# An opening reordered: early rows, held-back weight loads, weight magnitudes on ScalarE

### Which function is being tuned?

```python
# layer 0: layer norm, then a row made from the sequence's condition
out = (input - mean) * rsqrt(var + 1e-5) * weight + bias
out = out + tanh(convInfo @ lin_w.T + lin_b)[:, None, :]
x = out * weight + bias
# layer 1: RMS norm scaled by the condition, quantized feed-forward
h = x * ((cond @ norm_w.T + 1.0)[:, None, :] * rsqrt(mean(x * x) + 1e-6))
val, gate = split(h @ up_w.T)                    # up_w: 4096 x 512
h = val * gelu(gate)
h = round(h * 127 / max|h|) / (127 / max|h|)     # per token
wq = clip(round(down_w / mean|down_w|), -1, 1) * mean|down_w|
x = x + h @ wq.T                                 # down_w: 512 x 2048
# layer 2 (generated adapter) and layer 3 (attention, SwiGLU) follow
```

### Which lines change?

The layer-norm statistics of tile 0 are taken first on VectorE, the rows are finished next, and the copy of the feature results out of PSUM comes after them. SyncE loads up block 0 and the second tile, then waits for the first shift before it requests up blocks 1 to 3 and the down parts. ScalarE splits block 1 right after it has requested the shifts (before: after the square of tile 0), and block 2 before tile 0 starts. The four magnitude sums move from VectorE to ScalarE (Abs with an accumulated sum), which writes the magnitudes themselves into `down_q`, overwritten later. TensorE's sum over the partitions, the mean and the rounding move behind up block 1 of tile 1. An unused identity in bf16 is dropped.

```diff
 @block.sync
-        for j in range(2):
-            sp.dma_start(up_raw[:, j, :, :, :], a["up_t"][j, :, :, :, :]).then_inc(g.landed[j], 16)
-        load_x(Tile(0, 1))
-        for j in range(2, J):
+        for j in range(J):
+            if j == 1:
+                load_x(Tile(0, 1))
+                sp.wait_ge(s_shift[0], 16)
             sp.dma_start(up_raw[:, j, :, :, :], a["up_t"][j, :, :, :, :]).then_inc(g.landed[j], 16)
         for k in range(2):
             load_down(k, g.parts[k])
 @block.scalar
+        def magnitude(k):
+            part = slice(k * Q // C, (k + 1) * Q // C)
+            act.wait_ge(g.parts[k], 16)
+            nc.scalar.activation(g.down_q[:, part, :].rearrange("p q d -> p (q d)"),
+                                 down_raw[k % 2][:, :, :].rearrange("p q d -> p (q d)"), ACT.Abs,
+                                 accum_out=w_sum[:, k:k + 1]).then_inc(s_wsum, 1)
 ...
-            if t.i == 0:
-                weights_hi(2)
             gelu_block(t, 0)
 ...
-            if t.i == -1:
-                weights_hi(1)
             if t.i == 0:
                 weights_hi(3)
             gelu_block(t, 1)
 ...
+            if t.i in (0, 1):
+                magnitude(2 * t.i)
+            if t.i == 1:
+                magnitude(3)
             gen_out(t, 1)
             gelu_block(t, 2)
 ...
                 done.then_inc(s["h_hi"], 1)
+            if t.i == -1:
+                weights_hi(2)
+            if t.i == 0:
+                magnitude(1)
             gen_out(t, 2)
 ...
         weights_hi(0)
         act.wait_ge(s_rows_stored, 16)
         for t in range(2):
             act.dma_start(shift[t][:, :], g.row_dram[0, t, :].unsqueeze(0).to_broadcast([P, D]))\
                 .then_inc(s_shift[t], 16)
+        weights_hi(1)
         run(body, -1)
 @block.vector
             if t.i == 0:
-                magnitude(0)
-                magnitude(1)
                 weights_lo(2)
 ...
-                if t.i == 1:
-                    mean()
-                    dve.wait_ge(s_wq, 4)
-                nc.vector.tensor_tensor(qt[:, 2:3], qt[:, 1:2], g.mean_w[:, 2:3], ALU.mult).then_inc(s["deq"], 1)
+                if t.i != 1:
+                    dequantize(p)
 ...
-            if t.i == 1:
-                ternary(0)
             multiply(t, 0)
             if t.i == 0:
                 weights_lo(3)
+            multiply(t, 1)
             if t.i == 1:
+                mean()
+                dve.wait_ge(s_wq, 4)
+                dequantize(p)
+                ternary(0)
                 ternary(1)
-            multiply(t, 1)
-            if t.i == 0:
-                magnitude(2)
-            if t.i == 1:
-                ternary(2)
             multiply(t, 2)
             if n.exists:
                 h_lower(n)
-            if t.i == 0:
-                magnitude(3)
             if t.i == 1:
+                ternary(2)
                 ternary(3)
             fill()
             multiply(t, 3)
 
         first_tile = Tile(0, 0)
+        token_stats(first_tile)
         rows_first()
-        conditions()
-        token_stats(first_tile)
         wait(dve, s["stats"], first_tile, 1, 1)
         nc.vector.bn_aggr(stats[0][:, 6:8], stats[0][:, 0:6]).then_inc(s["meanvar"], 1)
         rows_last()
         layer_norm(first_tile)
+        conditions()
         weights_lo(0)
+        h_lower(first_tile)
         weights_lo(1)
-        h_lower(first_tile)
         run(body)
 @block.tensor
             up(t, 0)
             generate(t, 0)
+            up(t, 1)
+            generate(t, 1)
             if t.i == 1:
                 pe.wait_ge(s_wsum, C)
                 pe.wait_ge(s_const, 4)
                 nc.tensor.matmul(gen_bank[:, 0:C], ones[:, :], w_sum[:, 0:C], start=True, stop=True)\
                     .then_inc(s_wtotal, 1)
-            up(t, 1)
-            generate(t, 1)
             up(t, 2)
```

More of the change, by code:

```diff
@@ L157, in build @@
     g.ident = keep("ident", [P, P])
-    g.ident_bf = keep("ident_bf", [P, P], BF16)
     g.cond_f = keep("cond_f", [P, 5 * C, NT])
@@ L206, in phase_a @@
     h_q = sb("h_q", [P, FF], BF16)
-    ones = Plan(nc, sb.at, "a_early")("ones", [P, P])
     hq_t = sb("hq_t", [P, Q, P], BF16)
     x0 = [sb(f"x0_{i}", [P, D]) for i in range(LOOP)]
+    ones = Plan(nc, sb.at - D * 4, "a_early")("ones", [P, P])
     h_hi = [sb(f"h_hi{i}", [P, C, P], F32R) for i in range(2)]
@@ L349, in _ @@
                                 base=0, pattern=[[-1, P]], channel_multiplier=1).then_inc(s_ident, 1)
-        pool.wait_ge(s_ident, 1)
-        nc.gpsimd.tensor_copy(g.ident_bf[:, :], g.ident[:, :]).then_inc(s_ident, 1)
         pool.wait_ge(s_w2, 16)
@@ L483, in raw @@
             return down_raw[k % 2][:, :, :].rearrange("p q d -> p (q d)")
[L485 to L488, removed]
         def mean():
@@ L550, in residual, with dequantize @@
                                                x0[p.slot(LOOP)][:, :], ALU.mult, ALU.add).then_inc(s["x1"], 1)
+        def dequantize(p):
+            qt = quant[p.slot(LOOP)]
+            nc.vector.tensor_tensor(qt[:, 2:3], qt[:, 1:2], g.mean_w[:, 2:3], ALU.mult).then_inc(s["deq"], 1)
         def body(t, fill=lambda: None):
@@ L713, in _ @@
         features()
-        pe.wait_ge(s_ident, 2)
+        pe.wait_ge(s_ident, 1)
+        pe.wait_ge(s_feature_ready, 1)
         transpose_x(Tile(0, 0))
```

### What did one profiled run look like?

The page is one execution under the profiler, slowest core; times in us unless marked ns, Lnnn a source line. Parts: engine busy times, 40 slices in busy tenths (PEclk is TensorE's granted clock), DMA queues, the critical chain, the costliest instruction groups (busy, mean ns, idle before and its releaser), DMA issues.

```text
span 2824.6 us, 37824 instructions
## 1 busy us (share of the span) xinstructions
PE 2714.0 (96%) x13777; PEld 2067.3 (73%) x13808; DVE 1227.7 (43%) x2035; ACT 1037.2 (37%) x1979; POOL 709.8 (25%) x698
## 2 busy tenths in 40 slices
PE   4899999999999979999999997999999999999998
PEld 3667667676777757777777775888888888888887
DVE  4743433434444456776677664322222222222222
ACT  3122222222222156666666655433232323232221
POOL 1121111211112144444444432212121211111112
PEclk7999999999999989999999998999999999999999
DMA  6366565665654231112111112312121121221221
GB/s 247 94 168 149 150 167 150 163 154 149 168 149 94 73 107 57 56 58 72 56 56 56 63 65 100 97 53 68 52 68 61 60 76 58 66 75 45 80 77 45
DMA packets 293245, 268.45 MB, mean 95 GB/s; under 512 B 210352, under 2 KB 210352, under 8 KB 291184
## 3 DMA queue, kind: packets, MB, share of 16 engines
q1 hardware_dynamic: 292704, 265.82, 32.3%
q10 hardware_dynamic: 400, 0.72, 0.1%
HBM read 207.57 MB, written 42.14 MB: 88 GB/s over the span
## 4 chain that ended last, share of the span: by engine, by line
PE 82%; issue 7%; POOL 3%; DVE 3%; DMA 2%; ACT 2%; SPq 0%; POOLq 0%; DVEq 0%; ACTq 0%
PE bank L136 24%; PE bank L138 23%; PE bank L137 23%; PE bank L689 4%; PE bank L677 3%; PE bank L1104 2%; POOL b_prob L868 2%; PE bank L1142 1%; PE bank L1179 1%; DMA c_d_raw<-in_out_t 1%; POOL b_x_bu L878 1%; ACT b_prob_t L919 1%; PE bank L1601 0%; DMA a_hq_t<-a_h_q 0%; POOL b_x L893 0%
## 5 line engine op out<-in xcount | busy, mean ns | idle before, releaser
L136 PE MATMUL bank<-a_up_hi,a_h_hi 128*128 128x512 f32 x1024 | 414.1, 404 | 9.2 <-DVE a_h_lo L540 3.7
L136 PE MATMUL bank<-c_u_hi,c_w_hi 128*128 128x512 f32 x1024 | 403.7, 394 | 0.1
L138 PE MATMUL bank<-c_u_hi,c_w_lo 128*128 128x512 f32 x1024 | 401.2, 392 | 0.0
L137 PE MATMUL bank<-c_u_lo,c_w_hi 128*128 128x512 f32 x1024 | 401.1, 392 | 0.0
L138 PE MATMUL bank<-a_up_hi,a_h_lo 128*128 128x512 f32 x1024 | 400.4, 391 | 0.0
L137 PE MATMUL bank<-a_up_lo,a_h_hi 128*128 128x512 f32 x1024 | 400.1, 391 | 0.0
L1502 DVE TENSOR_TENSOR c_prod<-bank,c_prod 128x512 f32<-128x512 f32 x128 | 88.5, 691 | 643.5 <-PE bank L138 643.5
L1384 POOL TENSOR_TENSOR c_d_lo<-c_d_raw,c_d_hi 128x512 fp32r<-128x512 f32 x128 | 164.5, 1285 | 779.9 <-ACT c_d_hi L1428 779.9
L522 DVE TENSOR_TENSOR a_hidden<-bank,a_hidden 128x512 f32<-128x512 f32 x128 | 88.4, 691 | 488.5 <-PE bank L138 488.5
L136 PEld LDWEIGHTS bank<-a_up_hi,a_h_hi 128*128 128x128 f32 x1024 | 192.8, 188 | 90.1 <-issue 42.4
L1425 ACT ACTIVATE c_prod<-bank 128x512 f32<-128x512 f32 x128 | 76.5, 598 | 432.8 <-PE bank L138 431.8
(11 more groups left out here) (188 smaller groups left out, 4624.6 us busy)
## 6 DMA issues: line engine op xcount, KB each, us to landing
a_ring<-in_gen_t SPq DMA_DIRECT2D x128, 512.0 KB, 3.5
c_d_raw<-in_out_t SPq DMA_DIRECT2D x128, 256.0 KB, 2.8
gen_dram<-a_stage SPq DMA_DIRECT2D x128, 128.0 KB, 3.9
a_x<-in_x SPq DMA_DIRECT2D x32, 256.0 KB, 4.7
a_raw_up_raw<-in_up_t SPq DMA_DIRECT2D x4, 2048.0 KB, 19.8
x_dram<-a_x SPq DMA_DIRECT2D x32, 256.0 KB, 2.8
b_first_adapter<-gen_dram SPq DMA_DIRECT2D x16, 512.0 KB, 3.6
b_adapter<-gen_dram SPq DMA_DIRECT2D x16, 512.0 KB, 3.6
```

The costliest lines, as they stand in the source:

```text
L136: nc.tensor.matmul(out, a[0], b[0], start=first, stop=False)
L137: nc.tensor.matmul(out, a[0], b[1], start=False, stop=False)
L138: return nc.tensor.matmul(out, a[1], b[0], start=False, stop=last)
```

### How fast was the old version?

| | value |
|---|---|
| time before, median of 3 runs | 2826.7 us (2826.07 to 2828.16) |
| the profiled execution | 2826.47 us, its span 2824.6 us |
| mean granted TensorE clock | 0.983 |
| TensorE matmul busy | 2714.0 us (96%) |
| VectorE busy | 1227.7 us (43%) |
| ScalarE busy | 1037.2 us (37%) |
| GpSimd busy | 709.8 us (25%) |

### What did the forecast say?

TensorE, busy nearly without a gap from 130 us, was taken as the bound; only an earlier handover counts. First up and down products each 7 us earlier gave 2826.7 to 2819.5 us, range 2816.0 to 2823.0.

### Did it help?

Change in run time: -0.26%.

The changed kernel took 2818.86 us (median of 10 runs, 2816.05 to 2821.45), the kernel before 2826.2 us on the same chip in the same session (10 runs, 2822.86 to 2832.96). The ratio is 0.9974, with a 95% interval of 0.9965 to 0.9984: 7.3 us less, with an interval of about 4.5 to 9.9 us. The profiled execution has a span of 2819.0 us against 2824.6.

The account below looks back on a forecast made before the run.

Parts of the forecast that it names:

- The tail of the sum: Tile 1: last sums on ScalarE at about 84 us, then rounding (15 us), product pair, low part; down product at about 103.5.
- ScalarE still splits up block 0 before it requests the shifts: Opening, ScalarE: shift requests wait for block 0's split, go out at about 21.5 us and land at about 25.5.
- 3.7 us for block 1's low part: Opening, before the first up product: block 1's low half no longer stands between transpose and product, 3.7 us of wait.
- the distance between the two dates stays about 60 us: From first up product to first down product: unchanged at about 60 us, so an opening 7 us earlier gains about 7.
- the relief of VectorE by the sums: Tiles 0 and 1: VectorE loses four sums, not all on its path, since it waits for ScalarE's splits anyway.
- The strongest way to the other side: Held-back blocks land later and Abs costs table loads around each sum: 2829 us; slower by over 0.2% had chance 0.03.

### Why was the prediction right in its sum, and where its steps were wrong?

**What came true.** The prediction was 2819.5 us, and 2818.86 was measured. Its basis was that the change counts by how much earlier the opening hands TensorE over, at the first down product. That held: this product started at 103.69 us (predicted about 103.5, before 110.44), and from the start of tile 2 to the end the two kernels need 2708.9 and 2709.3 us. The tail of the sum held too: the last magnitude sum was expected at about 84 us and the down product 19.5 us behind it, and they came at 84.5 and 19.2 us. But on the way to 84 us two errors of about 4 us cancel: the first up product came 3.6 us earlier than predicted, and the stretch from it to the last sum was 45.1 us instead of 41. So the agreement within a microsecond is in part luck.

**The main cause** is the order on VectorE. It used to wait for TensorE's feature products before it finished the layer-0 rows, which were done at 25.33 us; now they are done at 12.98 us. They go to DRAM and come back as shift, and tile 0 can't be completed without it. With only VectorE's old opening order put back in the changed kernel, the first down product came at 111.24 us and the ratio to the kernel before was 1.0000 (0.9991 to 1.0009): nothing of the gain was left. (In that kernel the up blocks 1 to 3 were still requested only behind the first shift; the old order without this hold-back, or the early rows alone in the kernel before, were not run.) With only the opening changed and the magnitude sums left on VectorE, the first down product came at 104.08 us and the ratio was 0.9979 (0.9968 to 0.9989), as much as the whole change gives.

**The first step that failed: "ScalarE still splits up block 0 before it requests the shifts."** The requests were predicted for 21.5 us, after the split. They went out at 18.95 us, 1.07 us into an activation that ran from 17.88 to 21.5 us: a DMA request of ScalarE's own queue did not wait for the activation ahead of it, but only for the store of the rows. The shift was used at 22.5 us instead of 25.5, and blocks 1 to 3 were requested at 22.41 instead of 25.5. Block 1 landed 7.5 us later (8 estimated), so that tile 0 was squared at 33.44 us instead of 37, and the first up product started at 39.42 us instead of the predicted 43.

**A term that came out for another reason: 3.7 us for block 1's low part.** The prediction took TensorE's whole wait of 3.7 us ahead of the first up product for the low part of block 1, and let it vanish. The wait shrank to 2.4 us only: VectorE's low parts of tile 0 used to start 1.3 us late behind that work (49.14 us, ScalarE's high parts being done at 47.8), and now start with no delay (38.24). The other 2.5 us came from ScalarE, which before split block 1 between the square and the scaling of tile 0: the scaling started 3.4 us after the square's end, now 0.9 us. The prediction counted that split ahead of the square and not its absence behind it. From the square's start to the first up product it was 9.8 us before and is 6.0 now, 3.8 us less: the predicted 3.7, by luck.

**The next: "the distance between the two dates stays about 60 us."** It was 60.1 us before and is 64.3 us now. This took back what the first error had given. Before, the low part of block 1 (4.4 us on VectorE) stood ahead of the first up product; now it stands behind it, and VectorE still has to do it before tile 1's statistics. The prediction counted its leaving the path as a gain and left out its return. With the sums left on VectorE the distance was even 65.2 us, so the sums do not explain the growth. A fairer date for VectorE's chain is the end of that low part: 49.2 us before, 43.7 after, 5.5 us earlier.

**Too low: the relief of VectorE by the sums.** The prediction said that the sums were not all on its path. In tile 0 they nearly were: from the end of block 1's low part to the end of block 3's it was 21.4 us with the sums on VectorE and 17.9 us without them, 3.6 us for two sums of 4.4 us in all. But tile 1 took it all back. The last two sums stood on ScalarE behind tile 2's square and scaling, ended at 84.5 us, and TensorE waited 4.8 us for them; the mean started at 85.2 us, against 77.5 with the sums on VectorE. The move nets 0.4 us at the first down product in one pair of kernels and 1.0 us in the other (the kernel before with the sums alone moved, ratio 0.9996, 0.9986 to 1.0005); both are within the scatter of single traces. With the last two sums put just ahead of tile 2's square, the product came 2.25 us earlier (ratio 0.9957, 0.9943 to 0.9970, which overlaps the changed kernel's), and a shorter wait for a GELU behind the sums took their place.

**No effect seen: the hold-back of the loads.** With up blocks 1 to 3 and the down parts requested at once, and not behind the first shift, the first up product started at 39.02 us instead of 39.42 and the ratio was 0.9968 (0.9957 to 0.9978). The shift came later, at 31.7 us, since rows and shift met the weight loads (16 DMA engines busy at a share of 1.00 during the row store, 0.70 in the changed kernel), and block 1 was split earlier, at 27.4 us. The Trainium skill, "DMA: Bandwidth & Descriptors", section "Issuing engines are not separate DMA queues", says that transfers started from different engines run on the same 16 DMA engines and interleave; the row store here agrees: 2.4 us with nothing else in flight, 5.9 beside the rest of block 0's load, 8.6 with all blocks requested.

In the changed kernel it was block 1 that released tile 0: with its split moved behind tile 0's high parts the first up product started at 32.64 us and the first down product at 99.30, but the ratio, 0.9966 (0.9954 to 0.9978), can't be told from the changed kernel's 0.9974.

**The strongest way to the other side** was that the held-back blocks land late and table loads surround each sum. Block 1 landed 7.5 us after its request (8 estimated), and no table load stands beside a sum (in the first 125 us there are two, at 0.75 and 41.73 us, as many as before); each sum took 1.9 us, with a read-out of 0.2 us.

### What carries over to other kernels?

When a chain through DRAM opens a kernel, look in each engine's list for work that stands ahead of it and isn't needed by it: here three short row operations behind a PSUM copy that waits for 40 unrelated products cost 7.5 us in the changed kernel. Judge a reordering at the last date that everything passes through, not at the first engine start that it moves, because work taken from ahead of that start still has to be done behind it. And when work moves to an idle engine, check what it stands behind there: freed time on the busy engine is lost if the result comes later than that engine would have had it.

### What did the hardware show that was not expected?

A GpSimd operation ran long while VectorE subtracted two SBUF tiles. In the changed kernel, from the timelines of both engines:

```profile
44.44 4.39 DVE L519 TENSOR_TENSOR a_up_lo<-a_raw_up_raw,a_up_hi 128x4096 fp32r<-128x4096 f32 x1
...
44.60 4.28 POOL L359 TENSOR_TENSOR a_stats<-a_stats,keep_small 128x1 f32<-128x1 f32 x1 [9.56 <-DVE a_stats L573]
```

An addition of one column, 0.19 us elsewhere, took 4.28 us and ended with VectorE's operation. The same happened to the addition of the shift (5.01 us instead of 1.27) and, with block 1 split later, to a one-column addition between the square and the scaling of tile 0 (3.50 us), where it stood on the path. Where the addition of the shift started first, at 22.10 us with VectorE's subtraction at 22.27 (the changed kernel with the sums on VectorE), it took its usual 1.26 us and the subtraction 5.37 instead of 4.42. The Trainium skill, "SBUF — State Buffer", section "Who interferes with whom", says that a VectorE instruction with two SBUF inputs contends with a GpSimd instruction that reads SBUF; these rows agree.

ScalarE's queue requested a DMA 1.07 us into a running activation of 3.6 us; without the hold-back it was 3.5 us into it, and with the old order on VectorE 2.0 us. And after the same wait of 2.71 us TensorE was granted 0.67 of its clock over the next 5 us in one run and 0.50, its lower level of 1.2 GHz, in another: 15 against 12 products of the same shape. By an estimate from these rows (3 products at 0.33 us each) that moves the opening's dates by about a microsecond from one kernel to the next.
